# First pass of a small transformer taken two sequences at a time, with a new order of loads and constants

**Trace summary.** How to read it: one execution, slowest core, us unless ns; L and a number is a source line. 1 busy time by engine, 2 the same in 40 slices (tenths; PEclk the granted TensorE clock), 3 DMA queues, 4 the chain that set the end, 5 groups by cost and what they waited for, 6 DMA issues and landing times.

```text
span 1408.7 us, 41846 instructions
## 1 busy us (share of the span) xinstructions
PE 1304.8 (93%) x14296; PEld 1051.3 (75%) x14296; DVE 1289.0 (92%) x2594; ACT 948.6 (67%) x1902; POOL 1080.2 (77%) x1212
## 2 busy tenths in 40 slices
PE   4656899999999999999999999999999999999984
PEld 2435678888888788888888887888888888878863
DVE  7774899999999999999999999999999999999972
ACT  5573576677676776776676767777766766777752
POOL 3374788888888888888888888888888888888861
PEclk9786999999999999999999999999999999999997
DMA  5412111111101111010111011111111111111100
GB/s 167 119 40 60 27 25 21 27 26 22 23 22 26 26 26 26 19 26 19 26 27 24 21 28 43 41 41 40 35 34 41 41 30 26 41 41 41 41 16 23
DMA packets 158418, 50.91 MB, mean 36 GB/s; under 512 B 122803, under 2 KB 157598, under 8 KB 158366
## 3 DMA queue, kind: packets, MB, share of 16 engines
q1 hardware_dynamic: 149918, 46.03, 13.9%
q10 hardware_dynamic: 8448, 4.20, 1.0%
HBM read 12.46 MB, written 8.39 MB: 15 GB/s over the span
## 4 chain that ended last, share of the span: by engine, by line
PE 74%; DVE 9%; issue 5%; ACT 2%; POOL 1%; DVEq 0%; POOLq 0%; ACTq 0%
PE p_s L1212 7%; PE p_s L1202 6%; PE p_o L1223 5%; PE p_t L1229 4%; PE p_t L1164 4%; PE p_k L1223 4%; PE p_k L1173 3%; DVE rot L951 3%; PE p_s L1194 3%; PE p_key L1142 2%; PE p_q L1142 2%; PE p_q L1229 2%; PE p_v L1142 2%; PE p_v L1143 2%; PE p_v L1144 2%
## 5 line engine op out<-in xcount | busy, mean ns | idle before, releaser
L700 POOL TENSOR_TENSOR qk_n<-rot 128x1024 f32<-128x1024 f32 x128 | 305.7, 2388 | 9.6 <-DVE rot L951 9.0
L709 POOL TENSOR_TENSOR qk_n<-qk_n,rn 128x1024 f32<-128x1024 f32 x128 | 243.8, 1905 | 10.1
L717 POOL TENSOR_TENSOR oT_lo<-oT,oT_hi 128x512 fp32r<-128x512 f32 x128 | 164.2, 1283 | 10.8 <-ACT oT_hi L827 10.7
L982 DVE TENSOR_REDUCE mx<-p_s 128x4 f32<-128x512 f32 x256 | 171.7, 681 | 0.5
L989 DVE TENSOR_TENSOR below<-p_s,mx 128x512 f32<-128x512 f32 x256 | 169.1, 681 | 1.2
L812 ACT ACTIVATE probs<-p_s 128x512 f32<-128x512 f32 x256 | 145.9, 596 | 30.6 <-PE p_s L1212 23.8
L951 DVE TENSOR_TENSOR rot<-p_q,turns 128x1024 f32<-128x1024 f32 x128 | 154.7, 1208 | 5.3 <-ACT sq L788 4.5
L951 DVE TENSOR_TENSOR rot<-p_key,turns 128x1024 f32<-128x1024 f32 x128 | 155.4, 1214 | 1.4 <-POOL qk_n L700 1.3
L961 DVE TENSOR_REDUCE ss<-sq 128x16 f32<-128x1024 f32 x128 | 155.0, 1211 | 1.0
L1212 PE MATMUL p_s<-ident,below 128*128 128x128 f32 x1024 | 148.9, 273 | 5.1 <-DVE below L989 4.2
L820 ACT COPY oT<-p_t 128x512 f32<-128x512 f32 x128 | 74.4, 581 | 103.4 <-PE p_t L1229 103.4
(11 more groups left out here) (186 smaller groups left out, 3903.4 us busy)
## 6 DMA issues: line engine op xcount, KB each, us to landing
v_mix<-v_own SPq DMA_DIRECT2D x224, 128.0 KB, 2.7
u<-in_u SPq DMA_DIRECT2D x16, 256.0 KB, 3.0
first_sums<-u ACTq DMA_DIRECT2D x16, 256.0 KB, 2.3
acc<-first_sums SPq DMA_DIRECT2D x16, 256.0 KB, 3.0
out<-acc SPq DMA_DIRECT2D x16, 256.0 KB, 2.7
wqkv_raw<-in_wqkv SPq DMA_DIRECT2D x2, 768.0 KB
w_raw<-in_w SPq DMA_DIRECT2D x2, 341.0 KB
wo_raw<-in_wo SPq DMA_DIRECT2D x2, 256.0 KB
```

Of the source, the lines that this page charges most:

```text
L700: nc.gpsimd.tensor_tensor(qk_n[:, r % 2].rearrange("p a (h d) -> p a h d", h=2), rot[:, 0].rearrange("p a (h d) -> p a h d", h=2), rot_swa ...
L709: nc.gpsimd.tensor_tensor(qk_n[:, r % 2], qk_n[:, r % 2], rn[:, r % 2].unsqueeze(2).to_broadcast([P, 2 * HEADS, DH]), ALU.mult).then_inc(q ...
L717: nc.gpsimd.tensor_tensor(oT_lo[:, :, at], oT[:, r % 2], oT_hi[:, :, at].bitcast(F32), ALU.subtract).then_inc(o_lo_ready, 1)
L982: nc.vector.tensor_reduce(mx[:, g, :], p_s[g][:, :, :], AX.X, ALU.max).then_inc(max_done[g], 1)
```

**Starting point.**

| what | value |
|---|---|
| device time, median of 3 runs | 1406.68 us (1405.17 to 1410.39) |
| the profiled execution: its own time, span | 1410.54 us, 1408.7 us |
| busy in the span: PE, DVE | 1304.8 us (93%), 1289.0 us (92%) |
| busy in the span: POOL, ACT | 1080.2 us (77%), 948.6 us (67%) |
| share of the chain of waits: PE, DVE | 74%, 9% |

**Reference program.**

```python
xn = _layernorm(u)                                     # per token, eps 1e-5
# filter (_L0_attn_ref)
un = xn * rsqrt(mean(xn * xn) + 1e-6) * norm_w
dts = sigmoid(dt);  a = exp(-dts * abs(A))
u_proj = un @ Bmat                                     # 128 -> 64 states
x[t] = sum over s <= t of dts * a ** (t - s) * u_proj[s]
first = x @ C + D
# two layers (_L0_ffn_ref) on x = xn
for l in range(2):
    x = x + local_attention(shift_token(x) @ wqkv[l]) @ wo[l]
    h = _layernorm(shift_token(x)) * ln_g[l] + ln_b[l]
    a, g = split(h @ w1[l] + b1[l])
    x = x + (a * gelu(g)) @ w2[l] + b2[l]
return u + first + x
```

**Modification.** The first pass takes two sequences at a time, in eight pairs. The second scaling with its transposes (`un`, `unT`) is gone: ScalarE normalises instead of VectorE, the turned tokens are projected as they are, token by state, and VectorE scales the projection by the factor of each token (`rms`) and turns it to states by tokens, two sequences in the 128 partitions, for one scan. `sigmoid(dt)` is multiplied into `C`, and `D` into `b2` of the last layer. GpSimd makes the chain of small factors. `xT` is no longer written by ScalarE but by DMA from a copy, `xnT`. Small early inputs are loaded on ScalarE's queue; all other loads, the transfers to `xT` and the stores of the sums stand in SyncE's queue, the loads in the order in which they are used. `b1` is loaded as one row and added by a matmul of the fold. Splits of weights, tables and the fold are done between the pairs.

```diff
-    late = [(rot_raw[:, 0], i["rot_cos"]), (rot_raw[:, 1], i["rot_sin"]),
-            (q_mask_raw[:, :, :], i["q_mask"])]
...
-            late.append((w2_raw[0:HROWS[j], l, j], i["w2"][l, HM * j:HM * j + HROWS[j], :]))
-            for a in range(2):
-                at = a * HID + HM * j
-                late.append((b1_raw[0:HROWS[j], l, HB * a + j:HB * a + j + 1], vec(i["b1"][l, at:at + HROWS[j]])))
...
+    last_in = [(q_mask_raw[:, :, :], i["q_mask"]), (d_col[:, :], vec(i["D"]))]
+    for l in range(LAYERS):
+        last_in += [(w["b2"][:, l:l + 1], vec(i["b2"][l])),
+                    (w2_raw[:, l, 0:HB - 1], i["w2"][l, 0:(HB - 1) * HM, :].rearrange("(j p) d -> p j d", p=HM)),
+                    (w2_raw[0:HROWS[-1], l, HB - 1], i["w2"][l, (HB - 1) * HM:HID, :])]
...
+    @block.sync
+    def _(sp):
+        def load(b):
+            sp.dma_start(u[:, b * SEQ:(b + 1) * SEQ].rearrange("p (t d) -> p t d", t=TILES), u_tok[b]).then_inc(u_in[b // 2], 16)
+
+        def place_xT(m, g):
+
+            if not there(m):
+                return
+            at = (2 * m + g) * (SEQ + 1)
+            wait(sp, xnT_ready, 2 * m + g + 1)
+            sp.dma_start(w["xT"][0:WIN, at:at + SEQ], xnT[0:WIN, g]).then_inc(xT_in, 16)
+            sp.dma_start(w["xT"][WIN:P, at + 1:at + 1 + SEQ], xnT[WIN:P, g]).then_inc(xT_in, 16)
+
+        def store_sums(m):
+            if not there(m):
+                return
+            for g in range(2):
+                b = 2 * m + g
+                sp.wait_ge(acc_ready, b + 1)
+                sp.dma_start(acc_tok[b], u[:, b * SEQ:(b + 1) * SEQ].rearrange("p (t d) -> p t d", t=TILES)).then_inc(acc_out, 16)
+
+        for b in range(4):
+            load(b)
+        for dst, src in rots:
+            sp.dma_start(dst, src).then_inc(rot_in, 16)
+        for b in range(4, 6):
+            load(b)
+        for dst, src in wqkvs:
+            sp.dma_start(dst, src).then_inc(wqkv_in, 16)
+        for b in range(6, 8):
+            load(b)
+        for dst, src in outs:
+            sp.dma_start(dst, src).then_inc(out_in, 16)
+        for b in range(8, 10):
+            load(b)
+        for dst, src in hidden:
+            sp.dma_start(dst, src).then_inc(hidden_in, 16)
+        for b in range(10, 12):
+            load(b)
+        for dst, src in last_in:
+            sp.dma_start(dst, src).then_inc(late_in, 16)
...
+        for b in range(12, NB):
+            load(b)
+        for n in range(PAIR_STEPS + 3):
+            store_sums(n - 3)
+            place_xT(n - 1, 0)
+            place_xT(n - 1, 1)
+        sp.wait_ge(xT_in, 4 * 16 * PAIR_STEPS)
+        sp.wait_ge(acc_out, 16 * NB)
+
+    @block.gpsimd
+    def _(pool):
+        def inverse_deviations(m):
+
+            h, at = m % 2, 5 * m
+            pool.wait_ge(u_mv, m + 1)
+            nc.gpsimd.tensor_scalar(small[:, 0], mv[:, h, :, :, 1], 1e-5, None, ALU.add).then_inc(small_done, 1)
+            wait(pool, xn_ready, 2 * (m - 1))
+            wait(pool, small_done, at + 1)
+            nc.gpsimd.tensor_tensor(rstd[:, h], small[:, 0], exponent[:, :, :], ALU.pow).then_inc(small_done, 1)
+            wait(pool, small_done, at + 2)
+            nc.gpsimd.tensor_tensor(small[:, 1], mv[:, h, :, :, 0], rstd[:, h], ALU.mult).then_inc(small_done, 1)
+            wait(pool, small_done, at + 3)
+            nc.gpsimd.tensor_scalar(shift[:, h], small[:, 1], -1.0, None, ALU.mult).then_inc(shift_ready, 1)
+            nc.gpsimd.tensor_tensor(small[:, 2], mv[:, h, :, :, 1], rstd[:, h], ALU.mult).then_inc(small_done, 1)
+            wait(pool, small_done, at + 4)
+            nc.gpsimd.tensor_tensor(small[:, 3], small[:, 2], rstd[:, h], ALU.mult).then_inc(small_done, 1)
+            wait(pool, small_done, at + 5)
+            nc.gpsimd.tensor_scalar(small[:, 4], small[:, 3], 1e-6, None, ALU.add).then_inc(squares_ready, 1)
+            wait(pool, drive_ready, m - 1)
...
+        inverse_deviations(0)
+        scale_tables(0)
+        inverse_deviations(1)
+        scale_tables(1)
+        inverse_deviations(2)
+        inverse_deviations(3)
+        inverse_deviations(4)
+        rest_of_wo()
+        inverse_deviations(5)
+        rest_of_w2()
+        inverse_deviations(6)
+        inverse_deviations(7)
+        rest_of_wqkv(1)
...
+        def statistics(m):
+            if not there(m):
+                return
+            dve.wait_ge(u_in[m], 2 * 16)
+            wait(dve, u_mv, m)
+            for g in range(2):
                 for t in range(TILES):
-                    last = nc.vector.bn_stats(stats[:, half, t], tile_of_u(n, t))
-                last.then_inc(u_stat, 1)
...
+        def scale_drive(m):
+            if not there(m):
+                return
+            dve.wait_ge(projected, 2 * (m + 1))
+            dve.wait_ge(rms_ready, m + 1)
+            wait(dve, drive_turned, m)
+            nc.vector.tensor_tensor(drive[:, :, :, :], p_proj[m % 2][:, :, :, :],
+                                    rms[:, m % 2].rearrange("p g t -> p t g").unsqueeze(3).to_broadcast([P, TILES, 2, S]),
...
+        def scan(m):
+            if not there(m):
+                return
+            dve.wait_ge(drive_turned, m + 1)
+            wait(dve, y_done, 2 * m)
+            nc.vector.tensor_tensor_scan(states[:, :], decay[:, :], p_drive[:, :], 0.0, ALU.mult, ALU.add).then_inc(scanned, 1)
...
+        for n in range(PAIR_STEPS + 3):
+            statistics(n)
+            add_sums(n - 3)
+            scale_drive(n - 2)
+            variances(n)
+            scan(n - 2)
+            if n == 0:
+                set_up_decay()
+            if n == 4:
+                rest_of_wqkv(0)
+            if n == PAIR_STEPS:
+                constants_of_attention()
+            if n == PAIR_STEPS:
+                constants_of_hidden()
...
+        def normalise(m, g):
+            h = m % 2
+            act.wait_ge(shift_ready, m + 1)
+            wait(act, xn_turned, 2 * (m - 1) + g + 1)
+            for t in range(TILES):
+                last = nc.scalar.activation(xn[:, g, t], u[:, bass.ds((2 * m + g) * SEQ + t * D, D)], ACT.Identity,
+                                            scale=rstd[:, h, g, t:t + 1], bias=shift[:, h, g, t:t + 1])
+            last.then_inc(xn_ready, 1)
+
+        def copy_turned(m, g):
+            act.wait_ge(xn_turned, 2 * m + g + 1)
+            wait(act, projected, 2 * (m - 1) + g + 1)
+            wait(act, xT_in, 4 * 16 * m)
+            nc.scalar.copy(xnT[:, g], p_x[g][:, :]).then_inc(xnT_ready, 1)
...
-        def step(n, half):
-            if there(n - 2):
-                b = n - 2
-                act.wait_ge(rms_ready, b + 1)
-                act.wait_ge(xn_ready, b + 1)
-                wait(act, un_turned, b - 1)
-                for t in range(TILES):
-                    last = nc.scalar.activation(un[:, half, t], xn[:, half, t], ACT.Copy, scale=rms[:, half, t:t + 1])
-                last.then_inc(un_ready, 1)
...
-            if there(n - 1):
-                b, h = n - 1, 1 - half
-                act.wait_ge(xn_turned, b + 1)
-                nc.scalar.copy(w["xT"][0:WIN, bass.ds(b * (SEQ + 1), SEQ)], p_x[h][0:WIN, :])
-                nc.scalar.copy(w["xT"][WIN:P, bass.ds(b * (SEQ + 1) + 1, SEQ)], p_x[h][WIN:P, :]).then_inc(x_copied, 1)
...
-        iterations(act, step, LAG, before_drain=constants)
-        act.wait_ge(acc_out, 16 * NB)
+        for m in range(PAIR_STEPS):
+            for g in range(2):
+                normalise(m, g)
+            for g in range(2):
+                copy_turned(m, g)
+            if m == 2:
+                round_wqkv(0)
+            if m == 3:
+                round_wo()
+                round_w2()
+            if m == 4:
+                round_w1(0)
+                round_w1(1)
+            if m == 5:
+                round_wqkv(1)
...
+        def turn_normalised(m, g):
+            if not there(m):
+                return
+            pe.wait_ge(xn_ready, 2 * m + g + 1)
+            wait(pe, xnT_ready, 2 * (m - 1) + g + 1)
+            for t in range(TILES):
+                last = nc.tensor.transpose(p_x[g][:, P * t:P * (t + 1)], xn[:, g, t], w["ident"][:, :])
+            last.then_inc(xn_turned, 1)
...
+        def project(m, g):
+            if not there(m):
+                return
+            pe.wait_ge(xnT_ready, 2 * m + g + 1)
+            wait(pe, drive_ready, m - 1)
+            for t in range(TILES):
+                last = nc.tensor.matmul(p_proj[m % 2][:, t, g, :], xnT[:, g, P * t:P * (t + 1)], b_mat[:, :], start=True, stop=True)
+            last.then_inc(projected, 1)
...
+        def turn_drive(m):
+            if not there(m):
+                return
+            pe.wait_ge(drive_ready, m + 1)
+            wait(pe, scanned, m)
+            for t in range(TILES):
+                last = nc.tensor.transpose(p_drive[:, P * t:P * (t + 1)], drive[:, t].rearrange("p g s -> p (g s)"), w["ident"][:, :])
+            last.then_inc(drive_turned, 1)
+
+        def outputs(m):
```

(218 more changed lines are left out.)

128 lines of the change are left out of this document (21 added, 107 removed).

**After the run.** The edit hardly moved the run time (-0.33%).

Over 20 executions each, the kernel before took 1409.74 us (1404.13 to 1415.18) and the changed kernel 1403.86 us (1399.13 to 1410.44). The ratio is 0.9967, with a 95% interval from 0.9953 to 0.9981: a gain of about 4.7 us (0.33%) that is clear of the noise, and a third of the 15 us that were forecast.

A forecast was written before the change was run, and what follows sets the result against it. VectorE and hand-overs between engines pace the first pass: 18 us filling, 72 us for eight pairs and 13 us draining give 103 us, with 2 us for the queue 105 us; kernel 1391.5 us, range 1380 to 1403 us.

The forecast's parts named there:

- the 15 us that were forecast: First pass: forecast to end at 105 us instead of about 120 us, the whole time losing the same 15 us.
- only the first pass counts: Whole kernel: the change acts only on the first pass, to about 120 us; the second block is not touched.
- The filling: Start of the first pass: about 18 us before the eight pairs run at their pace.
- the wait for the last store: End of the first pass: waiting for the last store takes perhaps 3 us back.
- the pair, and the engine that paces it: Each pair of the first pass: VectorE work about 6.8 us, 9 us with hand-overs; eight pairs take 72 us.
- the fold leaves the path: End of the first pass: the fold, ending 3.7 us after the last sums, no longer adds to the pass.
- the one queue: SyncE's queue: transfers to `xT` wait behind all loads, second pair held until about 40 us; 2 us allowed on average.
- 105 us forecast: End of the first pass: forecast at 105 us, 15 us earlier, including 2 us for the queue.
- The forecast's way to the other side: First pass: second pair held until 45 us, later pairs 10 us each; pass ends near 128 us, kernel 1414 us; slower 0.05.

**Why the prediction was wrong.**

**The main cause.** The pairs brought what was forecast and more, but the first pass gave most of it back in two places that the change itself made: the transfers to `xT` stand behind all loads in one queue, which held the second pair for 13.7 us, and the fold of the feed-forward biases, now between two pairs and twice as many matmuls, held everybody for 11.2 us. With the transfers issued in order of use and the fold left out, the pass ended at 95.00 instead of 115.66 us in the profiles, and the kernel took 0.9818 (0.9787 to 0.9849) of the time before instead of 0.9967.

**Right: only the first pass counts.** The second block was untouched (1288.3 us before, 1286.6 after), so the time moved by what the pass lost in length. The filling (18 us forecast; the first pair's turned tokens were ready at 17.67 us, if that is what it meant) and the wait for the last store (3 us forecast, 3.15 measured) were right.

**Mis-sized, to the good: the pair, and the engine that paces it.** 9 us were forecast for each, with VectorE as the engine that sets the pace (6.8 us of work a pair; the trace has 43.7 us for all eight, 5.5 us a pair). The sums of the eight pairs begin between 46.97 and 111.22 us; less the fold, that is (64.25 - 11.2) / 7 = 7.6 us. TensorE's clock divides them: at full clock, where the 16 records of `p_y` take 1.16 us, two pairs' sums were 5.99 us apart (98.72 and 104.71 us); at half clock, where they take 2.08 us, 9.30 us (89.42 and 98.72 us). The two stretches (length, then busy time of PE, PEld, DVE, ACT and POOL, the granted clock of TensorE, and what DMA did):

```profile
89.40:98.70 9.30, 8.33 (x45) 7.59 (x46) 3.67 (x13) 4.36 (x10) 6.11 (x9) 0.50 0.42 115
98.70:104.70 6.00, 4.96 (x44) 4.30 (x44) 5.22 (x11) 1.17 (x2) 1.94 (x1) 0.92 0.63 173
```

At half clock TensorE is busy for 8.33 of 9.30 us and VectorE for 3.67; only at the higher clock is VectorE the busier of the two. Over seven gaps the better mean is worth some 10 us. With every pair at half clock 9 us would have been about right; the forecast had no term for the clock, so this gain was luck.

**The step that failed: "the fold leaves the path".** The forecast took the fold off the end, where it had lasted 3.7 us beyond the last sums, and gave it no price in its new place. But in TensorE's program the fold now stands ahead of work that the other engines need: it began at 76.07 us and took 11.2 us, and the sums' matmuls, the next transposes and so VectorE (14.52 us idle) and ScalarE (12.39 us idle) waited behind it. That it was on the path in full was shown by moving the same matmuls to the stretch from 30 to 41 us in which TensorE had nothing to do: the pass ended 11.3 us earlier, and the kernel took 0.9876 (0.9859 to 0.9893) of the time before.

**The term that was mis-sized: the one queue.** The forecast saw that the transfers to `xT` wait behind all loads and that the second pair's copy waits for them, until about 40 us, and then charged 2 us on average for a stall that the trace shows as 13.7 us, to 40.58 us. Putting only these transfers ahead of later loads brought the ratio from 0.9967 to 0.9906 (0.9883 to 0.9929), or 8.6 us, although 3.33 us of waiting stayed at the third pair: most of the wait was on the path, and 2 us for it were far too few. The loads themselves are not the limit as bytes: from 27 to 32 us the queue moved 44 GB/s, against 248 GB/s in the next 5 us, for it held pieces of `w2` that occupied few DMA engines. Moving those pieces back as well gained nothing that can be measured (0.9898), since they then held the next pair's transfers in the same queue.

**The sum once more.** 105 us forecast, less 10 for the shorter pairs, plus 11.7 for the queue (13.7 - 2) and 11.2 for the fold makes 118 us; measured 115.66. No run divides up the 2.3 us that are too many. That the time came out only 12.4 us above the forecast is in part luck: the shorter pairs hid some 10 of the 22.9 us that it had left out.

**The forecast's way to the other side** was that the transfers and copies wait for each other at every pair. They did not: after the second pair no copy waited for a transfer in the profile of the changed kernel.

**What stays open.** How much time the row of `b1` costs at the end of the pass. In the fold's own length it is the larger part at the lower clock (11.2 us with the row, 4.63 us without it in the kernel before). With only the row left out the fold took 2.50 us in its profile, but at the higher clock, and only 4.6 us of the 8.7 us saved reached the end of the pass, since a pair behind it ran at the lower clock. Nor was it tried what gives or takes TensorE's clock in the pass, though a pair at the lower clock took 3.3 us more than one at the higher (9.30 against 5.99 us).

**What to carry to other kernels.**

A queue is a program: whatever frees a buffer must stand in it ahead of what is needed later, and in this kernel pieces of a weight that used few DMA engines held up what stood behind them (44 against 248 GB/s). Work moved from the end into a pipelined loop is only free in a place where its engine waits anyway; look up that wait in the trace and put it there. A wait that you see in advance is to be charged as it stands, unless you can name the work that covers it.

**What the runs showed of the hardware that was not expected.**

- Many one-column matmuls are dear. The 48 records of the fold took 11.2 us at half clock, 233 ns each; 24 records without the row took 193 ns each at half clock (4.63 us, the kernel before) and 104 ns at full (2.50 us, the kernel without the row). With the row, 28 records took 141 ns each at full clock (64.78 to 68.73 us of the kernel with the transfers in order). The weights of one row cost nearly as much to load as those of 128: 284 against 312 ns (median of a weight load, 1x114 and 128x114). The Trainium skill, "TensorE: Matmul & The Clock Gate", section "LDWEIGHTS (loading the stationary operand)", says that the columns and not the rows set this time; the trace agrees within a tenth.
- TensorE stayed at half clock while busy. From 62 to 90 us of the changed kernel the granted clock was 0.50, its lower level of 1.2 GHz, with TensorE busy for 27.03 of 28 us:

```profile
62.00:90.00 28.00, 27.03 (x136) 25.70 (x135) 8.90 (x37) 11.44 (x24) 13.34 (x19) 0.50 0.27 72
```

- The granted clock's column is not enough to tell the level early in a run: it shows 1.00 from 41 to 62 us, and yet the same 16 records of `p_y` took 2.08 us at 44.82 us and 1.16 us at 51.72 us. The duration of a known matmul is the safer sign.
